# The mixing stage of a complex-valued tower: the interaction product with three real products, one state at a time

## The chip, the cores and the metric

The kernel runs on 1 core of one Trainium2 chip. The metric is the device time of one execution in microseconds. Engines are named PE (TensorE), DVE (VectorE), ACT (ScalarE), POOL (GpSimd) and SP (SyncE, which issues most transfers).

## What is computed

The kernel computes a whole recommendation tower for 1024 samples. A complex encoder gives each sample N = 4 states of D = 512 complex numbers; attention over the four states (8 heads) gives `out_r` and `out_i`. The change concerns what follows, cut to its core:

```python
attn_r = out_r @ Wo_r.T + bo_r
attn_i = out_i @ Wo_i.T + bo_i
R = einsum('bnd,ned->bne', attn_r, int_Wr) - einsum('bnd,ned->bne', attn_i, int_Wi)
I = einsum('bnd,ned->bne', attn_r, int_Wi) + einsum('bnd,ned->bne', attn_i, int_Wr)
```

`int_Wr` and `int_Wi` are 512 x 512 for each of the four states. The last stage then weighs the states with the cosine of their phase difference and a gathered strength, measures, and runs a small dense network.

## The kernel before, in words

Four stages follow each other, each a block with its own semaphores: encoder, attention (`attention_stage`), mixing (`mixing_stage`), top. Every engine runs its own program in order; what one makes and another uses is handed over by a semaphore, and a wait in front of an instruction holds all that stands behind it on that engine. Stages pass data through HBM: `attended` from attention to mixing, `mixed` from mixing to top.

Products are in full precision by parts: each operand is split into a high and a low part, and `mm3` (lines 35 to 40) issues three matmuls, high by high, high by low, low by high. ACT makes the high part, DVE or POOL the low one as the difference (`low_part`, line 43). A matmul here is 128 x 128 stationary with 512 moving columns. D is cut into DT = 4 chunks of 128, the samples into BT = 8 tiles of 128.

Attention works on a tile and half of the heads at a time. SP stores each head's output, real and imaginary, 128 KB each (lines 468 to 470): in `attended[tile, real/imaginary, row, state, sample]` a row of a tile is 2 KB in one piece.

The mixing stage (from line 928) goes through two pairs of states (NP = 2), and for each pair through four steps (STEPS) of two tiles (T = 2), eight steps in all. One step:

- SP loads `o_raw` for the pair and both tiles (`load_o`, lines 997 to 1006), 16 transfers of 128 KB. It waits until DVE has made `ot_lo` of the step before. The weights come in 256 KB pieces through eight raw slots (`load_w`): eight of `w_o`, 16 of `w_int` for a pair of states.
- ACT and DVE split `o_raw` to `ot_hi` and `ot_lo` (lines 1061, 1111), a step ahead, between the products of the step before.
- PE makes the output projection (lines 1139 to 1151): first the four chunks of the real part, then four of the imaginary, 12 matmuls each, into three banks of PSUM (`wo_ps`). A bank is free when `at_lo` of the output three before is made.
- ACT adds the bias and rounds to `at_hi` (line 1074), DVE makes `at_lo` (line 1117).
- PE waits for all eight `at_lo` (line 1152), and then makes for each of the four pairs of state and tile (G = 4) three accumulations: real by real, imaginary by imaginary, and the two crossed products in one (lines 1153 to 1172), 48 matmuls in four banks (`ri_ps`).
- ACT copies the first (line 1085) and the third (line 1087) to `ri_out`, DVE subtracts the second from the first (line 1127), and ACT issues the store of 512 KB to `mixed` (line 1091).

ACT casts the pieces of `w_int` (line 1035, `split_w_high`) in the first step of a pair, two in front of each bias, and POOL makes their low parts (line 1049). On POOL the 32 gathers of the strengths (line 1044) stand between the pieces of the first pair and those of the second. The steps in the middle of a pair are loops (`Fori`); the first and last are written out. `recurrent_tower` (line 1790) calls the stages and lays out `attended` (line 1795).

Of the kernel before, what the change touches and what calls it, by code (L numbers as in the profile page):

```python
# [6 lines left out]
ALU = mybir.AluOpType  # L7
# [9 lines left out]
P = 128  # L17
B = 1024
# [332 lines left out]
def attention_stage(nc, s_dram, w_qkv, b_qk, b_v, mask_dram, ident_dram, o_dram):  # L351
# [16 lines left out]
    with ExitStack() as ctx:  # L368
# [76 lines left out]
        def _(sp):  # L445
# [482 lines left out]
def mixing_stage(nc, o_dram, w_o, b_o, w_int, r_dram, ids, tables, idx, strength):  # L928

    T, NP = 2, 2
    STEPS = BT // T
    COLS = NP * T * P
    G = NP * T  # L940
    WO_BANKS, RI_BANKS = 3, 4
    RAW = 8
    RI = 3

    with ExitStack() as ctx:
# [7 lines left out]
        wi_hi, wi_lo = sb("wi_hi", [P, NP, 2, DT, D], F32R), sb("wi_lo", [P, NP, 2, DT, D], F32R)  # L953
        w_raw = sb("mix_w_raw", [P, RAW, D], F32)
# [3 lines left out]
        at_hi, at_lo = sb("at_hi", [P, 2, DT, COLS], F32R), sb("at_lo", [P, 2, DT, COLS], F32R)  # L958
# [3 lines left out]
        ri_ps = ctx.enter_context(nc.psum_tensor("ri_ps", [P, RI_BANKS, D], F32))  # L962

        consts_in = sem("mix_consts_in")
        w_in = [sem(f"mix_w_in_{slot}") for slot in range(RAW)]
        ids_in, gathered = sem("ids_in"), sem("gathered")
        w_hi_made, w_lo_made = sem("mix_w_hi_made"), sem("mix_w_lo_made")
# [3 lines left out]
        ri_done, r1_out, r_out, i_out = sem("ri_done"), sem("r1_out"), sem("r_out"), sem("i_out")  # L971
        r_stored = [sem("r_stored_0"), sem("r_stored_1")]


        WO_PIECES, WI_PIECES = 2 * DT, NP * 2 * DT

        def w_piece(i):
            if i < WO_PIECES:
                return [t[:].rearrange("p a b n -> p (a b) n")[:, i] for t in (wo_hi, wo_lo)]
            return [t[:].rearrange("p a b c n -> p (a b c) n")[:, (i - WO_PIECES) % WI_PIECES]  # L980
                    for t in (wi_hi, wi_lo)]

        def w_source(i):
            if i < WO_PIECES:
                return w_o[:, i]
            return w_int[:, i - WO_PIECES]

        FIRST = WO_PIECES + WI_PIECES
        TOTAL = FIRST + WI_PIECES

        block = ctx.enter_context(nc.Block())

        @block.sync
        def _(sp):
            sp.dma_start(bo[:], b_o).then_inc(consts_in, 16)

            def load_o(pair, step, nth):

                for ri in range(2):
                    if not isinstance(nth, int) or nth > 0:  # L1000
                        sp.wait_ge(ot_lo_made, ((nth - 1) * 2 + ri + 1) * DT)
                    for t in range(T):
                        for et in range(DT):
                            src = o_dram[step * T + t, ri, et * P:(et + 1) * P, pair * NP:(pair + 1) * NP]
                            to = o_raw[:, ri, et].rearrange("p (n t b) -> p t n b", n=NP, t=T)[:, t]
                            sp.dma_start(to, src).then_inc(o_in[ri], 16)

            def load_w(i):
                if i >= RAW:
                    sp.wait_ge(w_lo_made, i - RAW + 1)  # L1010
                sp.dma_start(w_raw[:, i % RAW], w_source(i)).then_inc(w_in[i % RAW], 16)

            load_o(0, 0, 0)
            for i in range(FIRST):
                load_w(i)
            sp.dma_start(idx[:], ids).then_inc(ids_in, 16)
            with sp.Fori(1, STEPS) as step:
                load_o(0, step, step)
            for i in range(FIRST, FIRST + RAW):
                load_w(i)  # L1020
            load_o(1, 0, STEPS)
            for i in range(FIRST + RAW, TOTAL):
                load_w(i)
            with sp.Fori(1, STEPS) as step:
                load_o(1, step, step + STEPS)
            for slot in range(2):
                sp.wait_ge(r_stored[slot], 16 * 2 * STEPS * G // 2)

        def split_w_high(act, i):
            act.wait_ge(w_in[i % RAW], 16 * (i // RAW + 1))  # L1030
            if i >= FIRST:

                groups = (i - FIRST) // (2 * DT) * T + T
                act.wait_ge(ri_done, ((STEPS - 1) * G + groups) * RI)
            nc.scalar.copy(w_piece(i)[0], w_raw[:, i % RAW]).then_inc(w_hi_made, 1)

        @block.gpsimd
        def _(pool):
            for i in range(TOTAL):
                if i == FIRST:  # L1040
# [7 lines left out]
                pool.wait_ge(w_hi_made, i + 1)  # L1048
                low_part(nc.gpsimd, w_piece(i)[1], w_raw[:, i % RAW], w_piece(i)[0]).then_inc(w_lo_made, 1)
# [3 lines left out]
        def _(act):  # L1053
            act.wait_ge(consts_in, 16)

            def high_of_out(nth, part):
                ri, et = part // DT, part % DT
                act.wait_ge(o_in[ri], 16 * T * DT * (nth + 1))
                if not isinstance(nth, int) or nth > 0:
                    act.wait_ge(wo_done, nth * 2 * DT)  # L1060
                nc.scalar.copy(ot_hi[:, ri, et], o_raw[:, ri, et]).then_inc(ot_hi_made, 1)

            def step_body(pair, step, pieces=(), following=True):

                nth = pair * STEPS + step
                for ri in range(2):
                    for dt in range(DT):
                        part = ri * DT + dt
                        for i in pieces[part * len(pieces) // 8:(part + 1) * len(pieces) // 8]:
                            split_w_high(act, i)  # L1070
                        act.wait_ge(wo_done, nth * 2 * DT + part + 1)
                        if not isinstance(nth, int) or nth > 0:
                            act.wait_ge(ri_done, nth * G * RI)
                        nc.scalar.activation(at_hi[:, ri, dt], wo_ps[:, (ri * DT + dt) % WO_BANKS], ACT.Identity,
                                             bias=bo[:, ri, dt:dt + 1]).then_inc(at_hi_made, 1)
                for g in range(G):
                    if following:
                        high_of_out(nth + 1, 2 * g)
                        high_of_out(nth + 1, 2 * g + 1)
                    i = nth * G + g  # L1080
                    slot = g % 2
                    act.wait_ge(ri_done, i * RI + 1)
                    if not isinstance(nth, int) or nth * G + g >= 2:
                        act.wait_ge(r_stored[slot], 16 * (nth * G // 2 + g // 2))
                    nc.scalar.copy(ri_out[:, slot, 0], ri_ps[:, (RI * g) % RI_BANKS]).then_inc(r1_out, 1)
# [7 lines left out]
            for part in range(2 * DT):  # L1093
                split_w_high(act, part)
                high_of_out(0, part)
# [769 lines left out]
```

## Time and profile before

| | us |
|---|---|
| median of 3 runs | 3407.15 |
| lowest and highest of them | 3407.06, 3408.08 |
| the profiled execution, its own time | 3404.11 |
| span of its trace (first to last instruction) | 3402.3 |
| mean granted TensorE clock | 0.961 of full speed |

All times in the rows below count from the start of the span. The page gives a summary of one execution; the other views are answers from its trace. In a row of the timeline the first number is the start, the second the length, both in us; what stands in brackets is the idle time of the engine before it and who ended it. A row in a group of instructions gives a mean in ns of one. Matmuls are pipelined, so their lengths overlap, and their ends are modelled.

### The profile page before, as it was taken

The numbers are of one execution on the slowest core, as the hardware profiler recorded it, in microseconds if no ns is written. First come the engines' busy times: TensorE is split into PE (matmuls) and PEld (weight loads), VectorE is DVE, ScalarE is ACT, GpSimd is POOL, SyncE is SP. The second block draws the span as 40 slices with busy tenths as digits, with TensorE's granted clock in tenths as the row PEclk, the third lists the DMA queues.
The fourth block names the chain that finished last, engine by engine and source line by source line (L and its number), as shares of the span: only waits on it lengthen the run. The fifth ranks groups of instructions, "written<-read, shape, count | busy, mean of one in ns | idle before, by whom it ended". The sixth has DMA issues, their size and how long they took to land. (4 is left out here: it accounts for less than half of the span.)

```text
span 3402.3 us, 46190 instructions
## 1 busy us (share of the span) xinstructions
PE 3109.2 (91%) x14800; PEld 2563.8 (75%) x14800; DVE 1363.4 (40%) x1582; ACT 1440.3 (42%) x2247; POOL 1324.3 (39%) x978
## 2 busy tenths in 40 slices
PE   8999999999999999988999999997999999347776
PEld 6888888877888888867888888885777777235555
DVE  1014433001014332006666666664211221599994
ACT  3224646223234545225655655664212321345443
POOL 4444445444444444442322532234300200366671
PEclk9999999999999999998999999998999999668889
DMA  4332333432333333333222322214221310320100
GB/s 149 96 109 93 96 120 130 161 123 85 96 109 96 98 115 127 121 124 103 69 57 66 93 66 52 71 40 136 71 92 49 99 49 37 109 75 31 53 31 7
DMA packets 225831, 297.77 MB, mean 88 GB/s; under 512 B 20176, under 2 KB 122960, under 8 KB 223568
## 3 DMA queue, kind: packets, MB, share of 16 engines
q1 hardware_dynamic: 209744, 260.89, 25.5%
q10 hardware_dynamic: 14976, 35.66, 2.8%
q8 instruction: 54, 0.88, 0.1%
q0 software_dynamic: 1024, 0.07, 0.1%
q14 instruction: 33, 0.27, 0.0%
HBM read 244.11 MB, written 52.43 MB: 87 GB/s over the span
## 5 line engine op out<-in xcount | busy, mean ns | idle before, releaser
L45 POOL TENSOR_TENSOR w_lo<-w_raw,w_hi 128x512 fp32r<-128x512 f32 x548 | 715.1, 1308 | 803.1 <-ACT w_hi L181 802.9
L181 ACT CAST w_hi<-w_raw 128x512 fp32r<-128x512 f32 x548 | 339.5, 623 | 852.8 <-PE enc_mm L40 834.3
L38 PE MATMUL enc_mm<-x_hi,w_hi 128*128 128x512 f32 x1664 | 651.5, 392 | 22.2 <-DVE x_lo L45 21.8
L40 PE MATMUL enc_mm<-x_hi,w_lo 128*128 128x512 f32 x1664 | 649.2, 390 | 0.0
L39 PE MATMUL enc_mm<-x_lo,w_hi 128*128 128x512 f32 x1664 | 649.2, 390 | 0.0
L38 PEld LDWEIGHTS enc_mm<-x_hi,w_hi 128*128 128x128 f32 x1664 | 313.5, 188 | 89.0 <-DVE x_lo L45 22.2
L39 PEld LDWEIGHTS enc_mm<-x_lo,w_hi 128*128 128x128 f32 x1664 | 313.5, 188 | 65.8 <-issue 1.0
L40 PEld LDWEIGHTS enc_mm<-x_hi,w_lo 128*128 128x128 f32 x1664 | 313.3, 188 | 65.2
L45 POOL TENSOR_TENSOR s_lo<-s_raw,s_hi 128x512 fp32r<-128x512 f32 x128 | 161.5, 1293 | 511.2 <-ACT s_hi L525 511.2
L38 PE MATMUL proj_ps<-s_hi,wq_hi 128*128 128x512 f32 x512 | 207.8, 406 | 18.6 <-DMA att_ident<-ident 18.6
L38 PE MATMUL ri_ps<-wi_hi,at_hi 128*128 128x512 f32 x512 | 203.3, 397 | 13.7 <-DVE at_lo L1117 13.7
L40 PE MATMUL ri_ps<-wi_hi,at_lo 128*128 128x512 f32 x512 | 202.7, 396 | 0.0
L39 PE MATMUL ri_ps<-wi_lo,at_hi 128*128 128x512 f32 x512 | 202.6, 396 | 0.0
L40 PE MATMUL proj_ps<-s_hi,wq_lo 128*128 128x512 f32 x512 | 201.2, 393 | 0.0
L38 PE MATMUL enc_mm<-h_hi,w_hi 128*128 128x512 f32 x512 | 201.0, 393 | 0.0
L39 PE MATMUL proj_ps<-s_lo,wq_hi 128*128 128x512 f32 x512 | 200.7, 392 | 0.0
L40 PE MATMUL enc_mm<-h_hi,w_lo 128*128 128x512 f32 x512 | 199.4, 389 | 0.0
L39 PE MATMUL enc_mm<-h_lo,w_hi 128*128 128x512 f32 x512 | 199.3, 389 | 0.0
L287 DVE TENSOR_TENSOR acc<-acc,norm 128x512 f32<-128x512 f32 x64 | 86.7, 1354 | 209.8 <-ACT norm L187 209.8
L303 DVE TENSOR_TENSOR acc<-acc,pre_r 128x512 f32<-128x512 f32 x32 | 31.8, 994 | 307.0 <-ACT pre_r L203 307.0
L38 PE MATMUL proj_ps<-wq_hi,s_hi 128*128 128x256 f32 x512 | 145.2, 284 | 0.0
L39 PE MATMUL proj_ps<-wq_lo,s_hi 128*128 128x256 f32 x512 | 145.1, 283 | 0.0
(205 smaller groups left out, 6124.7 us busy)
## 6 DMA issues: line engine op xcount, KB each, us to landing
w_raw<-w_enc SPq DMA_DIRECT2D x548, 256.0 KB, 2.7
s_raw<-s_both SPq DMA_DIRECT2D x128, 256.0 KB, 3.7
s_both<-s_out ACTq DMA_DIRECT2D x64, 256.0 KB, 2.2
attended<-o_sb SPq DMA_DIRECT2D x128, 128.0 KB, 2.3
o_raw<-attended SPq DMA_DIRECT2D x128, 128.0 KB, 2.5
mixed<-ri_out ACTq DMA_DIRECT2D x32, 512.0 KB, 2.6
states<-mixed SPq DMA_DIRECT2D x8, 2048.0 KB, 7.9
pre_i<-xT SPq DMA_DIRECT2D x8, 1024.0 KB, 10.5
```

The lines of the kernel that those rows point to most:

```text
L38: nc.tensor.matmul(out, w_hi, x_hi, start=start, stop=False, **more)
L39: nc.tensor.matmul(out, w_hi, x_lo, start=False, stop=False, **more)
L40: return nc.tensor.matmul(out, w_lo, x_hi, start=False, stop=stop, **more)
L45: return engine.tensor_tensor(lo, full, hi.bitcast(F32), ALU.subtract)
L181: nc.scalar.copy(w_hi[:, ch], w_raw[:, ch]).then_inc(w_hi_made, 1)
L287: nc.vector.tensor_tensor(acc2[:], acc2[:], norm[:, 0], ALU.add).then_inc(sq_summed, 1)
L303: nc.vector.tensor_tensor(acc[:], acc[:], pre[ENC[g]][:, f, :], ALU.add).then_inc(summed, 1)
```

## The change

The interaction is computed with three real products instead of four. With W = Wr + i Wi and a = ar + i ai, the kernel makes K1 = (ar + ai) Wr, K2 = ar (Wi - Wr) and K3 = ai (Wr + Wi); the results are I = K1 + K2 and R = K1 - K3.

- The stage works on one state at a time in steps of T = 4 tiles: two steps per state, eight in all, with 512 columns as before. Each state and tile has three products of 12 matmuls, in the order K2, K3, K1, in five banks (`k_ps`).
- The weights of a state come as four chunks of Wr and four of Wi. POOL makes Wr + Wi (`w_sum`, two slots) and, in place, Wi - Wr (`combine`), and the low parts of both; ACT casts the three high parts; DVE makes the low part of Wr. The order on POOL is written out. They are made in the first step of each state, ACT's casts standing in front of the biases.
- The operand ar + ai is made by ACT (`both`, the bias added a second time in single precision), completed by DVE from the imaginary bank, and split by ACT and DVE.
- The output projection alternates real and imaginary, chunk by chunk. PE no longer waits for all `at_lo` at once: the first product waits for the real parts, the second for the imaginary, the third for the sum.
- The result is made by two operations on DVE after ACT has copied K1; before, ACT made two copies and DVE one operation.
- `attended` is laid out as [real/imaginary, state, row, sample]. Attention's stores write runs of 512 B; mixing loads a step in eight transfers of 256 KB with runs of 2 KB.
- At the start SP loads the first piece of `w_o` ahead of `o_raw`. All steps are written out, without loops.

The diff, cut to its core:

```diff
                 for ri in range(2):
-                    sp.dma_start(o_dram[c, ri, head * HD:(head + 1) * HD],
-                                 o_sb[ri * HD:(ri + 1) * HD, h % 2]).then_inc(o_stored[h % 2], 16)
+                    to = o_dram[ri, :, head * HD:(head + 1) * HD, bass.ds(c * P, P)].rearrange("n d b -> d n b")
+                    sp.dma_start(to, o_sb[ri * HD:(ri + 1) * HD, h % 2]).then_inc(o_stored[h % 2], 16)
...
-    T, NP = 2, 2
-    STEPS = BT // T
-    COLS = NP * T * P
-    G = NP * T
-    WO_BANKS, RI_BANKS = 3, 4
-    RAW = 8
-    RI = 3
+    T = 4
+    HALF = BT // T
+    STEPS = N * HALF
+    COLS = T * P
+    WO_BANKS, K_BANKS = 3, 5
+    PARTS = 2 * DT
+    DIF, SUM, RE = 0, 1, 2
+    OF_R, OF_I, OF_SUM = 0, 1, 2
...
+            def load_o(step):
+                n, half = step // HALF, step % HALF
+                for ri in range(2):
+                    for et in range(DT):
+                        if step:
+                            sp.wait_ge(ot_lo_made, (step - 1) * PARTS + ri * DT + et + 1)
+                        src = o_dram[ri, n, et * P:(et + 1) * P, half * COLS:(half + 1) * COLS]
+                        sp.dma_start(o_raw[:, ri, et], src).then_inc(o_in[ri], 16)
+            def load_wo(i):
+                sp.dma_start(w_raw[:, i], w_o[:, i]).then_inc(w_in[i], 16)
+            def load_wi(n, dt):
+                for m in range(2):
+                    slot = 2 * dt + m
+                    if n == 0:
+                        sp.wait_ge(wo_lo_made, slot + 1)
+                    elif m == 0:
+                        sp.wait_ge(combined, 8 * (n - 1) + 2 * dt + 2)
+                        sp.wait_ge(re_lo_made, 4 * (n - 1) + dt + 1)
+                    else:
+                        sp.wait_ge(dif_lo_made, 4 * (n - 1) + dt + 1)
+                    sp.dma_start(w_raw[:, slot], w_int[:, (2 * n + m) * DT + dt]).then_inc(w_in[slot], 16)
...
+            load_wo(0)
+            load_o(0)
+            for i in range(1, PARTS):
+                load_wo(i)
             sp.dma_start(idx[:], ids).then_inc(ids_in, 16)
-            with sp.Fori(1, STEPS) as step:
-                load_o(0, step, step)
-            for i in range(FIRST, FIRST + RAW):
-                load_w(i)
-            load_o(1, 0, STEPS)
-            for i in range(FIRST + RAW, TOTAL):
-                load_w(i)
-            with sp.Fori(1, STEPS) as step:
-                load_o(1, step, step + STEPS)
+            for dt in range(DT):
+                load_wi(0, dt)
+            for step in range(1, STEPS):
+                load_o(step)
+                if step % HALF == 1 and step // HALF + 1 < N:
+                    for dt in range(DT):
+                        load_wi(step // HALF + 1, dt)
...
+            def combine(n, dt):
+                nth = 4 * n + dt
+                for m in range(2):
+                    pool.wait_ge(w_in[2 * dt + m], 16 * (n + 2))
+                if nth >= 2:
+                    pool.wait_ge(sum_lo_made, nth - 1)
+                re, im = w_raw[:, 2 * dt], w_raw[:, 2 * dt + 1]
+                nc.gpsimd.tensor_tensor(w_sum[:, dt % 2], re, im, ALU.add).then_inc(combined, 1)
+                pool.wait_ge(combined, 2 * nth + 1)
+                nc.gpsimd.tensor_tensor(im, im, re, ALU.subtract).then_inc(combined, 1)
...
+            for i in range(PARTS):
+                pool.wait_ge(wo_hi_made, i + 1)
+                low_part(nc.gpsimd, wo_lo[:, i // DT, i % DT], w_raw[:, i], wo_hi[:, i // DT, i % DT]
+                         ).then_inc(wo_lo_made, 1)
+            for n in range(N):
+                combine(n, 0)
+                combine(n, 1)
+                low_of_dif(n, 0)
+                low_of_dif(n, 1)
+                low_of_sum(n, 0)
+                low_of_sum(n, 1)
+                combine(n, 2)
+                low_of_dif(n, 2)
+                combine(n, 3)
+                low_of_dif(n, 3)
+                low_of_sum(n, 2)
+                low_of_sum(n, 3)
+                if n == 0:
...
+            def high_of_wi(n, dt):
+                if n:
+                    act.wait_ge(k_done, 3 * T * HALF * n)
+                act.wait_ge(combined, 8 * n + 2 * dt + 2)
+                nc.scalar.copy(wi_hi[:, DIF, dt], w_raw[:, 2 * dt + 1]).then_inc(wi_hi_made, 1)
+                nc.scalar.copy(wi_hi[:, SUM, dt], w_sum[:, dt % 2]).then_inc(wi_hi_made, 1)
+                nc.scalar.copy(wi_hi[:, RE, dt], w_raw[:, 2 * dt]).then_inc(wi_hi_made, 1)
...
+            def attn_high(step, dt, ri):
+                j = step * PARTS + 2 * dt + ri
+                act.wait_ge(wo_done, j + 1)
+                if step:
+                    act.wait_ge(k_done, 3 * T * step)
+                bank = wo_ps[:, j % WO_BANKS]
+                nc.scalar.activation(at_hi[:, ri, dt], bank, ACT.Identity,
+                                     bias=bo[:, ri, dt:dt + 1]).then_inc(at_hi_made, 1)
+                if ri == 0:
+                    if step or dt:
+                        act.wait_ge(both_lo_made, step * DT + dt)
+                    nc.scalar.activation(both[:], bank, ACT.Identity, bias=bo[:, ri, dt:dt + 1]).then_inc(at_hi_made, 1)
+            def both_high(step, dt):
+                act.wait_ge(both_made, step * DT + dt + 1)
+                nc.scalar.copy(at_hi[:, OF_SUM, dt], both[:]).then_inc(both_hi_made, 1)
...
+            for step in range(STEPS):
+                n, half = step // HALF, step % HALF
+                for dt in range(DT):
+                    if half == 0:
+                        high_of_wi(n, dt)
+                    attn_high(step, dt, 0)
+                    attn_high(step, dt, 1)
+                    both_high(step, dt)
+                for t in range(T):
+                    if step + 1 < STEPS:
+                        high_of_out(step + 1, 2 * t)
+                        high_of_out(step + 1, 2 * t + 1)
+                    k1_to_sbuf(step * T + t)
+                    store(step * T + t)
...
+            def attn_low(step, dt, ri):
+                j = step * PARTS + 2 * dt + ri
+                bank = wo_ps[:, j % WO_BANKS]
+                dve.wait_ge(at_hi_made, 3 * (step * DT + dt) + 2 + ri)
+                if ri:
+                    nc.vector.scalar_tensor_tensor(both[:], bank, bo[:, ri, dt:dt + 1], both[:],
+                                                   ALU.add, ALU.add).then_inc(both_made, 1)
+                nc.vector.scalar_tensor_tensor(at_lo[:, ri, dt], bank, bo[:, ri, dt:dt + 1],
+                                               at_hi[:, ri, dt].bitcast(F32),
+                                               ALU.add, ALU.subtract).then_inc(at_lo_made, 1)
+            def both_low(step, dt):
+                dve.wait_ge(both_hi_made, step * DT + dt + 1)
+                low_part(nc.vector, at_lo[:, OF_SUM, dt], both[:], at_hi[:, OF_SUM, dt]).then_inc(both_lo_made, 1)
+            def combine(i):
+                dve.wait_ge(k1_out, i + 1)
+                out = ri_out[:, i % 2]
+                nc.vector.tensor_tensor(out[:, 1], out[:, 0], k_bank(i, 0), ALU.add).then_inc(i_out, 1)
+                dve.wait_ge(i_out, i + 1)
+                nc.vector.tensor_tensor(out[:, 0], out[:, 0], k_bank(i, 1), ALU.subtract).then_inc(r_out, 1)
...
+            for step in range(STEPS):
+                n, half = step // HALF, step % HALF
+                for dt in range(DT):
+                    attn_low(step, dt, 0)
+                    attn_low(step, dt, 1)
+                    both_low(step, dt)
+                    if half == 0:
+                        low_of_re(n, dt)
+                for t in range(T):
+                    if step + 1 < STEPS:
+                        low_of_out(step + 1, 2 * t)
+                        low_of_out(step + 1, 2 * t + 1)
+                    combine(step * T + t)
...
+            def bank_free(i, q):
+                before = 3 * i + q - K_BANKS
+                if before >= 0:
+                    pe.wait_ge((i_out, r_out, k1_out)[before % 3], before // 3 + 1)
+            def product(step, t, q):
+                i, n = step * T + t, step // HALF
+                of, w, w_ready = ((OF_R, DIF, dif_lo_made), (OF_I, SUM, sum_lo_made), (OF_SUM, RE, re_lo_made))[q]
+                bank_free(i, q)
+                if t == 0:
+                    if of == OF_SUM:
+                        pe.wait_ge(both_lo_made, (step + 1) * DT)
+                    else:
+                        pe.wait_ge(at_lo_made, (step + 1) * PARTS - 1 + of)
+                cols = slice(t * P, (t + 1) * P)
+                for dt in range(DT):
+                    if t == 0 and step % HALF == 0:
+                        pe.wait_ge(w_ready, 4 * n + dt + 1)
+                    mm = mm3(nc, k_bank(i, q), (at_hi[:, of, dt, cols], at_lo[:, of, dt, cols]),
+                             (wi_hi[:, w, dt], wi_lo[:, w, dt]), dt == 0, dt == DT - 1)
+                mm.then_inc(k_done, 1)
+            for step in range(STEPS):
+                for dt in range(DT):
+                    attn_out(step, dt, 0)
+                    attn_out(step, dt, 1)
+                for t in range(T):
+                    for q in range(3):
+                        product(step, t, q)
...
-    attended = nc.dram_tensor("attended", (BT, 2, D, N, P), F32).ap()
+    attended = nc.dram_tensor("attended", (2, N, D, B), F32).ap()
```

## Rows read from the trace of the kernel before

**Rows 1.** The page: its first line.
```profile
span 3402.3 us, 46190 instructions
```

**Rows 2.** Busy time, instructions (x) and granted clock by window: the mixing stage.
```profile
core 0: us, PE busy (x) PEld busy (x) DVE busy (x) ACT busy (x) POOL busy (x), PEclk, DMA share, GB/s
2352.70:2381.06 28.36, 26.07 (x96) 18.93 (x97) 17.55 (x15) 19.93 (x36) 28.36 (x21) 0.90 0.70 200
2381.06:2910.30 529.24, 517.15 (x2208) 414.42 (x2208) 101.06 (x144) 115.02 (x191) 54.83 (x51) 1.00 0.20 65
```

**Rows 3.** Groups, mixing window: busy us, mean ns, idle before, releaser.
```profile
L38 PE MATMUL ri_ps<-wi_hi,at_hi 128*128 128x512 f32 x512 | 203.3, 397 | 13.7 <-DVE at_lo L1117 13.7
...
L38 PE MATMUL wo_ps<-ot_hi,wo_hi 128*128 128x512 f32 x256 | 102.9, 402 | 21.1 <-DVE ot_lo L45 20.4 <-DVE at_lo L1117 0.6
```

**Rows 4.** Timeline (start us, us) of PE: step 0 and step 1.
```profile
2381.87 0.40 PE L38 MATMUL ri_ps<-wi_hi,at_hi 128*128 128x512 f32 x1
...
2448.13 0.40 PE L40 MATMUL wo_ps<-ot_hi,wo_lo 128*128 128x512 f32 x1
2450.28 0.48 PE L38 MATMUL ri_ps<-wi_hi,at_hi 128*128 128x512 f32 x1 [1.75 <-DVE at_lo L1117]
```

**Rows 5.** Timeline of ACT and DVE at the same boundary.
```profile
2448.57 0.69 ACT L1074 ACTIVATE at_hi<-wo_ps,bo 128x512 fp32r<-128x512 f32 x1 [2.11 <-PE wo_ps L40]
...
2449.29 0.75 DVE L1117 SCALAR_TENSOR_TENSOR at_lo<-wo_ps,bo,at_hi 128x512 fp32r<-128x512 f32 x1 [2.05 <-ACT at_hi L1074]
```

**Rows 6.** Instructions of one tile: min/median/max ns, first and last start.
```profile
L1074 ACT ACTIVATE at_hi<-wo_ps,bo x64: 680/688/690, 2359.5 to 2863.7; 128x512 fp32r<-128x512 f32 x64
L1117 DVE SCALAR_TENSOR_TENSOR at_lo<-wo_ps,bo,at_hi x64: 734/751/752, 2364.4 to 2864.4; 128x512 fp32r<-128x512 f32 x64
...
L1061 ACT CAST ot_hi<-o_raw x64: 607/617/622, 2350.7 to 2831.9; 128x512 fp32r<-128x512 f32 x64
L45 DVE TENSOR_TENSOR ot_lo<-o_raw,ot_hi x64: 679/686/1990, 2351.4 to 2832.6; 128x512 fp32r<-128x512 f32 x64
...
L45 POOL TENSOR_TENSOR wi_lo<-mix_w_raw,wi_hi x32: 1268/1300/1730, 2363.9 to 2655.9; 128x512 fp32r<-128x512 f32 x32
...
L1381 POOL TENSOR_TENSOR inv<-sq x32: 1250/1708/2263, 2923.3 to 3285.0; 128x512 f32<-128x512 f32 x32
...
L1127 DVE TENSOR_TENSOR ri_out<-ri_out,ri_ps x32: 686/689/690, 2387.0 to 2904.8; 128x512 f32<-128x512 f32 x32
L1087 ACT COPY ri_out<-ri_ps x32: 585/585/588, 2392.6 to 2910.3; 128x512 f32<-128x512 f32 x32
```

**Rows 7.** Timeline around the start of the stage: SP, ACT, POOL, PE.
```profile
2337.83 8.11 SPq L1006 DMA_DIRECT2D o_raw<-attended  x16
2345.98 3.82 SPq L1011 DMA_DIRECT2D mix_w_raw<-w_o  x8
...
2350.14 0.62 ACT L1035 CAST wo_hi<-mix_w_raw 128x512 fp32r<-128x512 f32 x1 [16.09 <-DMA mix_w_raw<-w_o]
...
2357.95 0.61 ACT L1061 CAST ot_hi<-o_raw 128x512 fp32r<-128x512 f32 x1
...
2350.84 13.13 POOL L45 TENSOR_TENSOR wo_lo<-mix_w_raw,wo_hi 128x512 fp32r<-128x512 f32 x8 [25.27 <-ACT wo_hi L1035]
2363.92 20.49 POOL L45 TENSOR_TENSOR wi_lo<-mix_w_raw,wi_hi 128x512 fp32r<-128x512 f32 x16
...
2381.06 0.50 PE L38 MATMUL ri_ps<-wi_hi,at_hi 128*128 128x512 f32 x1 [1.56 <-DVE at_lo L1117]
```

**Rows 8.** Windows at the stage start, columns as in rows 2, then GB/s.
```profile
2340.00:2344.00 4.00, 0.00 (x0) 0.00 (x0) 0.00 (x0) 0.00 (x0) 0.00 (x0) 0.50 0.88 245
...
2352.00:2358.40 6.40, 5.57 (x11) 3.03 (x12) 6.40 (x5) 6.40 (x13) 6.40 (x5) 0.50 0.82 261
```

**Rows 9.** DMA issues: KB each, median us from issue to landing.
```profile
s_raw<-s_both SPq DMA_DIRECT2D x128, 256.0 KB, 3.7
...
attended<-o_sb SPq DMA_DIRECT2D x128, 128.0 KB, 2.3
```

More of the change, by code:

```diff
@@ L994, in _ @@
         def _(sp):
-            sp.dma_start(bo[:], b_o).then_inc(consts_in, 16)
[L997 to L1006, printed above, removed]
@@ L1053, in _ @@
         def _(act):
-            act.wait_ge(consts_in, 16)
[L1056 to L1085, printed above, removed]
-                    act.wait_ge(ri_done, i * RI + 3)
-                    nc.scalar.copy(ri_out[:, slot, 1], ri_ps[:, (RI * g + 2) % RI_BANKS]).then_inc(i_out, 1)
-                    act.wait_ge(r_out, i + 1)
-                    act.wait_ge(i_out, i + 1)
-                    n, t = g // T, g % T
-                    act.dma_start(r_dram[step * T + t, :, pair * NP + n], ri_out[:, slot]).then_inc(r_stored[slot], 16)
@@ L1093, in _, with high_of_wo @@
-            for part in range(2 * DT):
-                split_w_high(act, part)
-                high_of_out(0, part)
-            step_body(0, 0, range(WO_PIECES, FIRST))
-            with act.Fori(1, STEPS) as step:
-                step_body(0, step)
-            step_body(1, 0, range(FIRST, TOTAL))
-            with act.Fori(1, STEPS - 1) as step:
-                step_body(1, step)
-            step_body(1, STEPS - 1, following=False)
+            def high_of_wo(i):
+                act.wait_ge(w_in[i], 16)
+                nc.scalar.copy(wo_hi[:, i // DT, i % DT], w_raw[:, i]).then_inc(wo_hi_made, 1)
@@ new lines, in high_of_wi, with high_of_out @@
+            def high_of_wi(n, dt):
[5 more added lines that the diff above has]
+                nc.scalar.copy(wi_hi[:, RE, dt], w_raw[:, 2 * dt]).then_inc(wi_hi_made, 1)
+            def high_of_out(step, part):
+                ri, et = part // DT, part % DT
+                act.wait_ge(o_in[ri], 16 * DT * (step + 1))
+                if step:
+                    act.wait_ge(wo_done, step * PARTS)
+                nc.scalar.copy(ot_hi[:, ri, et], o_raw[:, ri, et]).then_inc(ot_hi_made, 1)
@@ new lines, in _ @@
+            act.wait_ge(consts_in, 16)
+            for part in range(PARTS):
+                high_of_wo(part)
+                high_of_out(0, part)
+            for step in range(STEPS):
[12 more added lines that the diff above has]
+                    store(step * T + t)
@@ L1130, in _, with low_of_out, low_of_re @@
-            for part in range(2 * DT):
-                low_of_out(0, part)
-            with dve.Fori(0, 2 * STEPS - 1) as nth:
-                step_body(nth)
-            step_body(2 * STEPS - 1, following=False)
+            def low_of_out(step, part):
+                ri, et = part // DT, part % DT
+                dve.wait_ge(ot_hi_made, step * PARTS + part + 1)
+                low_part(nc.vector, ot_lo[:, ri, et], o_raw[:, ri, et], ot_hi[:, ri, et]).then_inc(ot_lo_made, 1)
+            def low_of_re(n, dt):
+                dve.wait_ge(wi_hi_made, 12 * n + 3 * dt + RE + 1)
+                low_part(nc.vector, wi_lo[:, RE, dt], w_raw[:, 2 * dt], wi_hi[:, RE, dt]).then_inc(re_lo_made, 1)
@@ new lines, in _ @@
+            dve.wait_ge(consts_in, 16)
+            for part in range(PARTS):
+                low_of_out(0, part)
+            for step in range(STEPS):
+                n, half = step // HALF, step % HALF
+                for dt in range(DT):
[9 more added lines that the diff above has]
+                    combine(step * T + t)
@@ L1174, in _, with attn_out @@
[L1174 to L1179 removed]
+            def attn_out(step, dt, ri):
+                j = step * PARTS + 2 * dt + ri
+                if j >= WO_BANKS:
+                    pe.wait_ge(at_lo_made, j - WO_BANKS + 1)
+                for et in range(DT):
+                    if dt == 0:
+                        pe.wait_ge(ot_lo_made, step * PARTS + ri * DT + et + 1)
+                        if step == 0:
+                            pe.wait_ge(wo_lo_made, ri * DT + et + 1)
+                    cols = slice(dt * P, (dt + 1) * P)
+                    mm = mm3(nc, wo_ps[:, j % WO_BANKS], (wo_hi[:, ri, et, cols], wo_lo[:, ri, et, cols]),
+                             (ot_hi[:, ri, et], ot_lo[:, ri, et]), et == 0, et == DT - 1)
+                mm.then_inc(wo_done, 1)
```

129 lines of the change are left out of this document (33 added, 96 removed).

## The prediction

> **What bounds the kernel now.** I read the views in this order. The first line of the page gives the profiled span of 3402.3 us [rows 1]; the execution's own time is 3404.11 us, so 1.8 us lie around the span, and it stands 3.0 us below the median of the three runs, 3407.15 us. I make the sum against 3404.1 and add 3.0 at the end. Busy time by window then shows the mixing stage: 28.4 us from TensorE's (PE's) first matmul to its first interaction product, and 529.2 us from there to its last, with PE at the full granted clock and busy for 517 of them, while VectorE (DVE) has 101, ScalarE (ACT) 115 and GpSimd (POOL) 55 [rows 2]. PE is the bound and the others have room. The groups show what PE does: three kinds of matmul with 512 executions each make 1536 for the interaction (32 pairs of state and tile, four real products of four chunks, three matmuls each), and 3 times 256 make 768 for the output projection [rows 3]. The mean of 397 ns is not what one costs, since they overlap. What one costs is its pitch in the timeline: from the fourth matmul of step 0's products to the last projection matmul of step 1 are 284 pitches in 66.26 us, 0.2333 us each [rows 4]. Twelve matmuls, one bank, thus take 2.80 us.
>
> The rest is a stall at each step boundary. The products may start only when the last `at_lo` is made: the last projection matmul starts at 2448.13, ACT's bias at 2448.57, DVE's low part at 2449.29, and the product at 2450.28 [rows 4, 5]. That is 2.15 us, less one pitch, and about 0.1 for the first matmul after a wait: 2.0 us. Seven such boundaries explain the window: 2207 pitches are 514.9 us of 529 [rows 2]. The wait view alone puts 13.7 us on eight of them [rows 3].
>
> **The change, part by part.**
>
> *Matmuls removed.* Three products for four: 32 times 12 fewer, 384 at 0.2333 us [rows 4], 89.6 us on the engine that bounds the stage. The form (128x128 stationary, 512 moving) and the projection's count stay. Against this price stands a rule of the Trainium skill, "TensorE: Matmul & The Clock Gate", Back-to-back issue gap: 512 columns at the full clock follow each other after N/2.4 plus 2.5 ns, 216 ns. By it the saving would be an estimated 83 us; the trace does not agree, each matmul here comes 233 ns after the last, and the trace decides.
>
> *Boundaries of the four odd steps (1, 3, 5, 7), where no weights are prepared.* The first product now needs only `at_lo` of the real part, made while PE does the last 2.80 us bank. The second needs the imaginary one: from the last matmul's start 0.44 to ACT, 0.72 to DVE, 0.7 for the new sum (priced as `at_lo`, its nearest row), 0.75 for `at_lo`: 2.6 us [rows 5, 6]. The first product covers it, as it ends at 0.23 + 2.80 = 3.03. The third needs the sum's low part, another 0.6 on ACT and 0.7 on DVE, 4.0 us at most against 5.8. All hidden, the nearest with 0.4 us to spare. Gain 4 x 2.0 = 8.0 us.
>
> *Boundaries of the even steps 2, 4, 6, where a state's weights are prepared.* Here every engine's queue counts. Let 0 be the end of the last product. ACT still copies K1 and waits for DVE's two 0.69 us operations before its store, so it is free at about 2.2. It now casts three weight chunks (0.52 us apart; 15 intervals in 7.81 us [rows 7]) ahead of each pair of bias operations, and those casts wait for POOL's `combined`. POOL has two sums of the new state ready a step ahead (its loads are asked for a step, 240 matmuls or 56 us, ahead). Its second low part waits for ACT's casts of chunk 1, at about 8.4; low, low, low, sum, difference at 1.30 us each [rows 6] bring `combined` of chunk 2 to 14.9. ACT's casts then end at 16.5, its bias and `both` at 17.7, its half of the sum at 19.8; `combined` of chunk 3 is there at 19.5, so ACT casts until 21.4 and has `at_hi` and `both` at 22.6. DVE has four or five operations per chunk, with low_re in front of the next `at_lo`, and ends `at_lo` of the last real part at about 23.8. PE's eight banks take 22.4, so it stands 1.5 us. Where POOL and DVE meet, both slow down, which the next paragraph prices; with that it is up to 2.5. I take 2.0, as much as is lost there now: no gain, no loss.
>
> *Port sharing.* DVE's `ot_lo` takes 0.686 us as a rule and up to 1.99, and POOL's `wi_lo` 1.30 and up to 1.73 [rows 6]; eight `wo_lo` beside eight `ot_lo` at the start took 13.13 us, 1.64 each [rows 7]. DVE's operations on a PSUM bank stay at 0.75 all the same [rows 6]. A state now takes 16 POOL operations where eight stood, and DVE has two operations per chunk with both inputs in SBUF. Per even step some eight meetings at 0.35 to 1.3 us of delay each, partly beside PE's work. The Trainium skill, "SBUF — State Buffer", Who interferes with whom, has it that the pair of ports is held by one of the two for a whole instruction while the other blocks fully, when DVE has two SBUF inputs and GpSimd reads; the maxima agree. The full price is a rival below.
>
> *First step.* Now PE starts at 2352.70 and its products at 2381.06 [rows 2, 7]. `o_raw` (2.1 MB) lies ahead of the first weight chunk, and ACT starts at 2350.14. The new order lets chunk 0 and the real half in first, but chunk 1 still lies behind all of `o_raw` at some 245 GB/s [rows 8], so I take only 1 us for it: POOL's eight lows end at 2362.9 for 2363.92. Then ACT's first bias waits behind POOL's first sum and difference (2.6), three casts (1.6), bias and `both` (1.2), DVE (0.8): PE, which has three banks and would go on at about 2366, starts its fourth output at 2369.2. Five outputs (14.0) and the ring of the even steps, drawn out to 3.2 us by POOL that has nothing ready ahead, put the first product at 2386.4, 5.3 us later than before. Bounds: 3 if DVE and POOL meet rarely, 10 if the granted clock, at half until 2358.4 [rows 8], stays low over the new waits. POOL's gathers move behind this and nobody waits for them in this stage.
>
> *End.* The last pair's K1 copy (0.59) is followed by two DVE operations of 0.69 [rows 6] where only a copy was: 1.5 us more.
>
> *Attended rows.* Each 128 KB store now goes out in runs of 512 B where it had 2 KB. Nearest rows: 2.3 us to landing for that store, 3.7 for a 256 KB load in 512 B runs [rows 9]. SP issues as many; within the attention stage the double buffer covers 1.4 us. At its end, where ACT waits for a slot and the next stage for the last store, it costs 0 to 2.8 us; I take 0.2, nearer the 128 KB row. The loads are half as many with longer runs, a step ahead.
>
> *Loops written out.* Nearest row: the window's 529.2 less 514.9 and 14.0 leaves 0.3 us for all loop turns [rows 2]. Zero; and the written-out step 0 shows no gap of its own.
>
> Sum: -89.6 - 8.0 + 0 + 5.3 + 1.5 + 0.2 = **-90.6 us**, 3313.5 for the profiled execution, 3316.5 for the median.
>
> **Rivals.**
> A. *The ring of POOL, ACT and DVE sets the pace of the even steps.* For it: ACT's bias stands behind casts that wait for POOL, DVE's `at_lo` behind low_re, and the rows' maxima (1.99, 1.73). Against: PE has three banks of slack. If four chunks take 28 us for 22.4, it costs 5 to 6 us more per state, 20 in all, -70: 3337.
> B. *Everything is hidden, the first step too*: -89.6 - 14.0 + 1.5 = -102: 3305. Against it stands the order on ACT.
> C. *Slower than before: a state's weights are prepared in full view.* Place: ACT's in-order queue at each of the four changes of state. If casts, sums and lows ran one after the other with PE standing, each change would cost 16 x 1.30 for POOL, 12 x 0.52 for ACT and some 3 for a load, 30 us, 120 in all: 3316.5 + 120 = 3437, 29 us slower than now. It decides from 90.6 / 4 = 23 us of standing per change. Against it: two chunks are ready ahead and PE has 22.4 us of projection that needs none of it.
> D. *It does not do what it says*: the count would show 1536 interaction matmuls still; the diff leaves no room for it.
>
> **How the numbers follow.** The forecast has 0.6, A 0.2, B 0.14, cases between A and C 0.03, C as a loss 0.02, no change 0.01. The range reaches from a little below B, 3303, to A, 3337. About 0.2%, 7 us, is what a measurement of this kernel can tell from no change. Faster 0.96, same 0.02, slower 0.02.
>
> **What would show it.** Interaction matmuls 3 x 384; pitch still 0.233; no idle of PE before the products of steps 1, 3, 5, 7; 1.5 to 2.5 us before those of 2, 4, 6; in step 0 a wait of about 3 us before the fourth output; the last interaction matmul starting at about 2818 us for 2910 (the start of the span being common). Waits over 5 us per state, on `at_lo` behind casts, would speak for A. A pitch above 0.24, or an attention stage longer by over 3 us, would make the sum wrong at a place I priced at nothing.

## The result, and the profile after

The changed kernel takes 3319.76 us, median of four runs (3315.15 to 3321.72), against 3407.11 for the kernel before in the same comparison: a ratio of 0.9746 (95% interval 0.9731 to 0.976), 87.4 us less. Run once more beside later experiments it took 3317.36 against 3406.22, 88.9 us less. The forecast was 3316.5. The profiled execution took 3315.15, its span 3313.0 for 3402.3.

The changed kernel's matmuls in the mixing stage (groups by form: busy us, mean ns, idle before) answer to [rows 3]:

```profile
L38 PE MATMUL k_ps<-wi_hi,at_hi 128*128 128x512 f32 x384 | 152.2, 396 | 7.1 <-issue 5.3 <-DVE at_lo L1158 1.7
...
L38 PE MATMUL wo_ps<-ot_hi,wo_hi 128*128 128x512 f32 x256 | 103.6, 405 | 24.4 <-DVE ot_lo L45 21.9 <-DVE at_lo L1158 2.4
```

There are 384 executions per kind where there were 512, at nearly the same mean (396 ns for 397). The idle time before products is 7.1 us for 13.7. Its busy time by window answers to [rows 2], and shows the stage's two parts and the top stage:

```profile
core 0: us, PE busy (x) PEld busy (x) DVE busy (x) ACT busy (x) POOL busy (x), PEclk, DMA share, GB/s
2348.00:2386.20 38.20, 28.32 (x96) 19.41 (x96) 26.11 (x24) 22.76 (x41) 32.01 (x22) 0.85 0.58 183
2386.20:2817.95 431.75, 426.36 (x1824) 341.86 (x1824) 188.18 (x246) 139.83 (x236) 100.61 (x82) 1.00 0.23 80
2817.95:3313.00 495.05, 314.59 (x1089) 216.78 (x1088) 400.13 (x364) 216.79 (x387) 276.68 (x147) 0.80 0.15 51
```

PE makes 1824 matmuls from the first product on, for 2208. DVE and POOL have almost doubled their work and still are far from the bound: 188 and 101 us busy of 432. PE's timeline shows every wait of over 1 us from step 0's fourth output on:

```profile
2368.70 0.50 PE L38 MATMUL wo_ps<-ot_hi,wo_hi 128*128 128x512 f32 x1 [2.39 <-DVE at_lo L1158]
...
2386.24 0.50 PE L38 MATMUL k_ps<-wi_hi,at_hi 128*128 128x512 f32 x1 [1.73 <-DVE at_lo L1158]
...
2500.28 0.47 PE L38 MATMUL k_ps<-wi_hi,at_hi 128*128 128x512 f32 x1 [1.79 <-issue]
...
2614.30 0.47 PE L38 MATMUL k_ps<-wi_hi,at_hi 128*128 128x512 f32 x1 [1.78 <-issue]
...
2728.30 0.47 PE L38 MATMUL k_ps<-wi_hi,at_hi 128*128 128x512 f32 x1 [1.77 <-issue]
```

The products of the odd steps are missing from the list: they no longer wait. Those of steps 2, 4, 6 wait as long as before. "Issue" hides who released them; the other engines' timeline at 2500 tells:

```profile
2491.75 0.62 ACT L1080 CAST wi_hi<-mix_w_raw 128x512 fp32r<-128x512 f32 x1 [2.29 <-POOL mix_w_raw L1033]
...
2496.58 0.61 ACT L1080 CAST wi_hi<-mix_w_raw 128x512 fp32r<-128x512 f32 x1
2497.10 0.61 ACT L1081 CAST wi_hi<-mix_w_sum 128x512 fp32r<-128x512 f32 x1
2497.62 0.61 ACT L1082 CAST wi_hi<-mix_w_raw 128x512 fp32r<-128x512 f32 x1
2498.14 0.68 ACT L1097 ACTIVATE at_hi<-wo_ps,bo 128x512 fp32r<-128x512 f32 x1
2498.72 0.67 ACT L1102 ACTIVATE at_both<-wo_ps,bo 128x512 f32<-128x512 f32 x1
...
2497.32 1.79 DVE L45 TENSOR_TENSOR wi_lo<-mix_w_raw,wi_hi 128x512 fp32r<-128x512 f32 x1
2499.43 0.75 DVE L1158 SCALAR_TENSOR_TENSOR at_lo<-wo_ps,bo,at_hi 128x512 fp32r<-128x512 f32 x1 [0.32 <-ACT at_both L1102]
```

DVE makes the last real `at_lo` at 2499.43, right after ACT's `at_both`, which stands behind three casts, and those behind a wait of 2.3 us for POOL. The product follows its end at 2500.2. So the chain is closed by ACT, though DVE was free only 0.3 us earlier.

### The profile page after: what moved, and what is told of

Its sections match the earlier page's. It is cut to its first block and busy times, and to the rows that moved or that the text cites. A ratio compares the mean times of both kernels' runs of the same rounds, so it can differ in the third digit from the quotient of the medians.

```text
span 3313.0 us, 44846 instructions
## 1 busy us (share of the span) xinstructions
PE 3024.7 (91%) x14416; PEld 2493.9 (75%) x14416; DVE 1460.4 (44%) x1694; ACT 1467.1 (44%) x2295; POOL 1372.7 (41%) x1010
## 5 line engine op out<-in xcount | busy, mean ns | idle before, releaser
L38 PE MATMUL k_ps<-wi_hi,at_hi 128*128 128x512 f32 x384 | 152.2, 396 | 7.1 <-issue 5.3
L40 PE MATMUL k_ps<-wi_hi,at_lo 128*128 128x512 f32 x384 | 151.9, 396 | 0.0
L39 PE MATMUL k_ps<-wi_lo,at_hi 128*128 128x512 f32 x384 | 151.8, 395 | 0.0
L40 PE MATMUL proj_ps<-wq_hi,s_lo 128*128 128x256 f32 x512 | 144.9, 283 | 0.0
```

The source lines that it names most:

```text
L38: nc.tensor.matmul(out, w_hi, x_hi, start=start, stop=False, **more)
L39: nc.tensor.matmul(out, w_hi, x_lo, start=False, stop=False, **more)
L40: return nc.tensor.matmul(out, w_lo, x_hi, start=False, stop=stop, **more)
```

## The experiments

In each, the time from PE's first product to its last (431.5 us in the changed kernel, 528.9 before) and from the first projection matmul to the last product (469.8 and 557.2; "the stage" below) are read from the timeline beside the medians. They are more exact than those: over thirteen profiles the top stage, which no experiment touches, varies from 487.5 to 493.4 us. The experiments ran in three groups, each with the kernel before beside it, so medians of two groups are best compared by what each saves against that.

**The boundary, put back and taken away.** e1, in the changed kernel:

```diff
-                        pe.wait_ge(at_lo_made, (step + 1) * PARTS - 1 + of)
+                        pe.wait_ge(at_lo_made, (step + 1) * PARTS)
```

> The changed kernel, but the first product of each step waits for all eight at_lo again, as the kernel before did. Theory (a step boundary costs what lies between the last projection matmul and the last at_lo, and the change hides it on odd steps): PE stands before the products of steps 1, 3, 5, 7 for 0.44 + 0.72 + 0.70 + 0.75 less one pitch of 0.23 and plus 0.1, 2.5 us each, 10 in all; in steps 2, 4, 6 the last imaginary at_lo ends 1.33 us after the last real one, 1.3 each, and 1.3 in step 0: together +15 us. Rival (the wait is covered otherwise, or its cost comes back as a shorter wait at the second product): within 3 us of the changed kernel.

3336.1 us, 16.3 above the changed kernel (71.7 saved for 87.4, so 15.7 by the savings); from first to last product 450.3 us, 18.8 more. The waits before the products of odd steps are 2.31 us where there were none, those of even steps 3.09 for 1.78. An odd boundary costs 2.5 us (the wait and a slower first matmul), an even one 1.3 more: 4 x 2.5 + 3 x 1.3 = 14. The rest, 4.8 us, goes with three falls of the granted clock, below.

e2, in the kernel before:

```diff
-                pe.wait_ge(at_lo_made, (nth + 1) * 2 * DT)
+                pe.wait_ge(at_lo_made, nth * 2 * DT + DT)
...
+                        if g == 0 and q == 1:
+                            pe.wait_ge(at_lo_made, (nth + 1) * 2 * DT)
```

> The kernel before, with the wait for all eight at_lo split: the real by real product waits for the four real ones, the imaginary by imaginary one for all. Nothing else of the change. Theory: each of the eight boundaries loses its stall of about 2.0 us, as the first product (2.80 us) covers the last at_lo (1.95 us after the last projection matmul starts): -16 us, 3391. Rival (the first products are held by their bank or by ACT, which is still busy, so that the stall moves on to the second product): -0 to -5 us.

3390.2 against 3407.77, ratio 0.9953 (0.994 to 0.9967). The stage from its first matmul takes 541.6 us, 15.6 less, and no wait of over 0.3 us stands before any product. From first to last product it is 515.0 us, which is 2207 pitches and nothing else. The boundary gain can be had in three lines, without the change.

**The matmuls.** e3:

```diff
-                for dt in range(DT):
+                for dt in list(range(DT)) * (2 if of == OF_SUM else 1):
```

> The changed kernel, with the K1 product made twice into the same bank (the second time from the start, so the outputs are the same): 384 more matmuls, as many as the change took away, with nothing else moved. Theory (PE's pitch of 0.2333 us bounds the stage outside the boundaries, at this count as well): +89.6 us against the changed kernel. Rival (another engine or the evacuation of banks sets a part of the pace with three products, so that some of these matmuls are hidden): less than +80 us.

3407.53 us, the time of the kernel before (ratio 0.9999, 0.999 to 1.0008). From first to last product it takes 521.05 us, 89.6 more than the changed kernel, 0.2332 us per matmul. So all 384 matmuls had counted in full, and no other engine held the stage back between boundaries. That the total is that of the kernel before says something else: what the rest of the change gains at the boundaries, 7.8 us, and what it costs at the start and the end, 7.2 us, nearly cancel.

**The rows of `attended`.** e4 stores and lays them out as before, and loads:

```diff
-                        src = o_dram[ri, n, et * P:(et + 1) * P, half * COLS:(half + 1) * COLS]
-                        sp.dma_start(o_raw[:, ri, et], src).then_inc(o_in[ri], 16)
+                        src = o_dram[half * T:(half + 1) * T, ri, et * P:(et + 1) * P, n].rearrange("t d b -> d t b")
+                        to = o_raw[:, ri, et].rearrange("p (t b) -> p t b", t=T)
+                        sp.dma_start(to, src).then_inc(o_in[ri], 16)
```

> The changed kernel with the attended rows as before: stores in runs of 2 KB, and the loads of a step as eight transfers of 256 KB in runs of 512 B. Theory (the layout of the rows matters only at the end of attention and at the start of mixing): the attention stage ends 0.8 us sooner, as the store lands in 2.3 and not 2.6 us; the real half of o_raw comes later, by 0 to 2 us, but the first projection waits for the second weight chunk anyway; in all -1 to +1 us. Rival (runs of 512 B at the loads hold back every step): more than +3 us.

3319.83 us, no difference. The trace has two that nearly cancel. From attention's last matmul to the next stage's first transfer (`bo`) it is 6.75 us in the changed kernel and 5.38 in e4, as before (5.33); from there to the first product 48.0 and 48.9. (In e4's profile the clock also fell at the products of step 0, for 1.5 us more behind them.) The DMA issues of the changed kernel, then SP's timeline of the changed kernel and of e4:

```profile
attended<-o_sb SPq DMA_DIRECT2D x128, 128.0 KB, 2.6
o_raw<-attended SPq DMA_DIRECT2D x64, 256.0 KB, 3.3
```

```profile
2338.22 0.36 SPq L1005 DMA_DIRECT2D bo<-b_o  x1
2338.64 0.43 SPq L991 DMA_DIRECT2D mix_w_raw<-w_o  x1
2339.11 3.90 SPq L988 DMA_DIRECT2D o_raw<-attended  x8
```

```profile
2338.75 0.36 SPq L1006 DMA_DIRECT2D bo<-b_o  x1
2339.16 0.42 SPq L992 DMA_DIRECT2D mix_w_raw<-w_o  x1
2339.63 5.87 SPq L989 DMA_DIRECT2D o_raw<-attended  x8
```

**The ring of the even steps, and step 0.** e5, on ACT:

```diff
-                    if half == 0:
+                    if half == 0 and n:
                         high_of_wi(n, dt)
...
                     both_high(step, dt)
+                    if half == 0 and n == 0:
+                        high_of_wi(n, dt)
```

> The changed kernel; in step 0 alone ACT makes a chunk's three weight casts behind its biases and its half of the sum, no longer in front. Theory (in step 0 PE's fourth output waits because ACT's first bias stands behind casts that wait for POOL's first sum and difference): the wait of 2.4 us before the fourth output goes, the projection ends at about 2380 for 2384.3, but POOL's low part of the last difference then ends at about 2385 and holds the fourth chunk of the first product: -3 us. Rival (POOL's chain sets the start of the products whatever ACT does): 0 to -1 us.

3314.14 against 3406.48, 92.3 saved for the changed kernel's 87.4 and 88.9. From the first projection matmul to the first product it is 34.8 us for 38.3, the 3 us expected and a little more. The stage as a whole was no shorter in the profile (469.7 us): the clock fell twice, at the products of step 0 and of step 2.

e6, POOL's order:

```diff
-                low_of_dif(n, 1)
                 low_of_sum(n, 0)
-                low_of_sum(n, 1)
                 combine(n, 2)
-                low_of_dif(n, 2)
+                low_of_dif(n, 1)
+                low_of_sum(n, 1)
                 combine(n, 3)
+                low_of_dif(n, 2)
                 low_of_dif(n, 3)
```

> The changed kernel with POOL's order changed: low difference 0, low sum 0, sum and difference of chunk 2, low difference 1, low sum 1, sum and difference of chunk 3, then the rest. Theory (the stall before the products of even steps comes from ACT's casts of chunk 2, which wait 2.3 us for POOL's difference): these are then ready 6 us sooner, the stalls of steps 2, 4, 6 fall from 2.0 to 0.5 us each and step 0's products start 2.7 us sooner: -7 us. Rival (DVE, with the low part of the real weights in front of the next at_lo, or the port shared with POOL, holds them): 0 to -2 us.

3308.22 against 3406.48, ratio 0.9711 (0.9698 to 0.9724). From first projection matmul to last product 462.6 us, 7.2 less, as expected: 2.4 in front of the first product and 4.8 behind it. The waits of steps 2, 4, 6 are gone (0.5 was expected). One of over 0.3 us is left before products in PE's timeline, at step 0:

```profile
2382.91 0.50 PE L38 MATMUL k_ps<-wi_hi,at_hi 128*128 128x512 f32 x1 [0.88 <-DVE at_lo L1158]
```

e7 (the counts that wait for `combined` are raised to match):

```diff
                 nc.gpsimd.tensor_tensor(w_sum[:, dt % 2], re, im, ALU.add).then_inc(combined, 1)
+                pool.wait_ge(combined, 3 * nth + 1)
+                nc.gpsimd.tensor_tensor(w_sum[:, dt % 2], re, im, ALU.add).then_inc(combined, 1)
```

> The changed kernel with POOL's sum of each chunk made twice: one more POOL operation of 1.3 us per chunk, four per state. Theory (the even steps are held by POOL's sum and difference of chunks 2 and 3 through ACT's queue): each even step's stall grows by 2.5 us and step 0 by 5 us: +12 us. Rival (POOL has room and the even steps are held by DVE or by ACT's own work): less than +3 us.

3332.11 against 3406.48, 13.0 more than the changed kernel (74.4 saved for 87.4). The waits before the products of even steps are 3.0 us for 1.8, and a second one of 1.4 appears inside their projection: 2.7 per step for 2.5 expected. The first product is 4.2 us later counted from the first projection matmul (5 expected). In the profile the stage is 17.5 us longer and not 12, as the clock fell at the products of steps 0, 2 and 6. POOL's sum and difference are on the path of the even steps.

e8, on DVE:

```diff
                     both_low(step, dt)
-                    if half == 0:
-                        low_of_re(n, dt)
+                if half == 0:
+                    for dt in range(DT):
+                        low_of_re(n, dt)
```

> The changed kernel with DVE's low parts of the real weights (1.78 us each beside POOL) made after the chunks' at_lo and not between them. Theory (the last at_lo of an even step starts as soon as ACT has made its input; DVE is free by then): 0, within 1.5 us. Rival (DVE's operations beside POOL set the pace of the even steps): the stalls of steps 2, 4, 6 fall by more than 1 us each, -4 us or more.

The low part of the real weights now takes 0.68 us in place of 1.78, but the waits of steps 2, 4, 6 fall only from 1.78 to 1.45 us, the stage to 468.8, 1.0 less. The median is 3315.43 against 3406.48, 91.1 saved: by it alone the gain would be 2 to 4 us, within what the runs of one kernel spread. DVE beside POOL is slowed, but this operation does not set the pace.

**A better version.** e9 has e6 and e8, and on ACT:

```diff
-                    if half == 0:
+                    if half == 0 and step + dt:
                         high_of_wi(n, dt)
...
                     both_high(step, dt)
+                    if step + dt == 0:
+                        high_of_wi(n, dt)
```

> The changed kernel with three edits that the runs before speak for: POOL's order as in e6, DVE's low parts of the real weights last as in e8, and in step 0 ACT's casts of chunk 0 alone behind the first biases. Theory (e6 took 7.1 us from the stage and left a wait of 2.4 us before step 0's fourth output and 0.9 us before its products, both from ACT's queue): the time from the first projection matmul to the last product, 469.7 us in the changed kernel and 462.6 in e6, falls to about 460.6. Rival (in step 0 POOL's chain then sets the start of the products): 462 to 463, as in e6.

3309.36 against 3406.22, from first projection matmul to last product 462.8, as the rival had it. The wait before the fourth output is gone, but 2.5 us stand before the products instead: ACT's last casts wait for POOL at 2379.07, and the clock then fell, which cost another 1.3 us. Without that fall it would be 461.5, between the two, so the number alone does not decide; this wait of ACT for POOL speaks for the rival:

```profile
2379.07 0.62 ACT L1080 CAST wi_hi<-mix_w_raw 128x512 fp32r<-128x512 f32 x1 [0.86 <-POOL mix_w_raw L1033]
```

e10 adds another order of loads at the start (`load_o` takes the halves it is to load):

```diff
-            load_o(0)
-            for i in range(1, PARTS):
+            load_o(0, [0])
+            for i in range(1, DT):
+                load_wo(i)
+            load_o(0, [1])
+            for i in range(DT, PARTS):
                 load_wo(i)
```

> e9 with the loads at the start in another order: weight chunk 0, the real half of o_raw, weight chunks 1 to 3, the imaginary half, weight chunks 4 to 7. Theory (PE waits 2.8 us for its second chunk because weight chunk 1 lands behind all 2.1 MB of o_raw, and POOL's eight low parts begin that much later): the low parts end some 3 us sooner counted from the first transfer, and the products start 3 us sooner than in e9: -3 us against e9. Rival (POOL and DVE alternating on their shared operations set the pace, or the imaginary half is then late): 0 to -1 us.

3306.36 against 3406.22, ratio 0.9708 (0.9695 to 0.9721), 3.0 less than e9 and the lowest median of all; its interval overlaps e6's, but its stage of 458.8 us is also 3.7 shorter than e6's. It is 3.9 shorter than e9's, 1.3 of it the clock. POOL's second low part starts 5.3 us after its first for 8.2 in e9.

**The changed kernel once more.** e11, without an edit.

> The changed kernel itself, once more, beside e9 and e10. Expected: its time of before, 3319.8 us, within 3 us; from the first projection matmul to the last product 469.7 us, plus 1.5 us for each place where the granted clock falls, if it falls.

3317.36 us; 469.7 from first projection matmul to last product, with no fall of the clock in between. (The first profile of this kernel had one in step 0; see the last section.) Against e10, run beside it, e10 is 11.0 us faster.

## Why the prediction was right, step by step

| term | forecast | measured |
|---|---|---|
| matmuls, 384 | -89.6 | -89.6 (e3, the same number put back) |
| odd steps' boundaries | -8.0 | no wait there; with the term above -97.6 forecast, -97.4 read |
| even steps' boundaries | 0, at 2.0 each | 1.78 us of wait for 1.75 |
| start: to the first product | +5.3 and 0.2 | +5.8, counted from attention's last matmul |
| end | +1.5 | +1.4 (last matmul to the first transfer of the top stage: 5.58 us for 4.20) |
| sum | -90.6 | -90.2; the span -89.3, the medians -87.4 and -88.9 |

The 528.9 us from first to last product became 431.5. Attention ended 0.6 us sooner by chance and the top stage ran 1.5 longer, inside its spread of six; these two lead from -90.2 to the span's -89.3. The loops written out and the order of loads at the start had no experiment with the old form; the sum leaves nothing for the first, and the second lies within the start's term.

*The pitch.* It stayed at 0.233 us. The rule of the Trainium skill, "TensorE: Matmul & The Clock Gate", Back-to-back issue gap, weighed in the prediction, would have given an estimated 83 us; e3's 89.6 stands against it. The section calls those 216 ns an isolated gap and gives 131 ns for a sustained stream of weight loads and matmuls, an estimated 50 us here, which the prediction did not say; the measured 233 ns agrees with neither.

*The even steps.* The chain that was worked out, ACT's queue behind POOL's sum and difference of chunk 2, is the one the trace shows (2.29 us of wait), and e6 and e7 move the stall both ways by about what it says. The 2.0 us taken for it, 1.78 of waiting and the slow first matmul, was right, and so was the mechanism. Rival A, the ring setting the pace at 5 us per state more, fell: the wait is 1.78 us, and e8 shows that DVE's low part of the real weights costs 0.3 of it.

*Step 0.* The fourth output was forecast at 2369.2 and started at 2368.70; the first product at 2386.4 and 2386.24. That it fits so well is luck, for two errors cancel. From the stage's first transfer to the first product it is 4.4 us more than before, where 5.3 were forecast: POOL's eight low parts ended at 2361.9 and not 2362.9, since the first was made alone during the wait for chunk 1. And the end of attention took 1.4 us more than before and not 0.2.

*Attended rows.* This is the term that was most mis-sized: 0.2 was taken inside bounds of 0 to 2.8. The store in runs of 512 B lands in 2.6 us for 2.3 [rows 9], eight of them are issued in a row at the stage's end, and e4 shows 1.4 us there, of which 0.9 comes back at the loads. How one store's 0.3 us becomes 1.4 was not looked into.

*Port sharing.* DVE's low part of the real weights takes 1.78 us beside POOL, its `at_lo` from the sum 0.69 alone. The rule of the Trainium skill, "SBUF — State Buffer", Who interferes with whom, agrees; its full price did not fall due, as e8 takes 1.1 us from each of these operations and gains 0.3 us a state.

*The other side.* Rival C, weights prepared in full view, would have shown PE standing over 20 us per state; it stood 1.8.

## What to carry to other kernels

Where PE bounds a stage, price a change by the pitch in the timeline times the count, not by mean or busy time, and then walk each boundary with all in-order queues; here the first was exact to a microsecond, and so were the waits of the boundaries. The start of the stage was not: there two errors of about 1 us cancelled. A first product that needs only early operands can hide the whole chain that brings the last operands out of PSUM, and that alone is worth trying before an algebraic change: e2's three lines took 17.6 us. When engines hand weights round in a ring, order the producer by when the in-order consumer asks, not by kind.

## What was not expected

The granted clock falls at short waits, sometimes. In e5 it did so after a wait of 1.77 us, as long as those that left it alone in the changed kernel:

```profile
2497.34 0.48 PE L38 MATMUL k_ps<-wi_hi,at_hi 128*128 128x512 f32 x1 [1.77 <-issue]
...
2498.18 0.63 PE L38 MATMUL k_ps<-wi_hi,at_hi 128*128 128x512 f32 x1
2498.60 0.63 PE L39 MATMUL k_ps<-wi_lo,at_hi 128*128 128x512 f32 x1
...
2501.53 0.40 PE L40 MATMUL k_ps<-wi_hi,at_lo 128*128 128x512 f32 x1
```

For some eight matmuls the pitch is 0.43 us and not 0.23, and the profile's granted clock is 0.50 from 2498.1 to 2501.4, the lower of its two levels (1.2 for 2.4 GHz). Its mean over six us is 0.72 (the third number from the end; columns as in the windows above):

```profile
2497.00:2503.00 6.00, 5.66 (x18) 4.52 (x19) 5.97 (x6) 1.70 (x4) 5.92 (x5) 0.72 0.27 87
```

The step takes 1.5 us longer: 115.6 us from there to the products of step 4, for 114.0 in the changed kernel. It happened at the products of three of e1's four odd steps (waits of 2.31 us) but in none of its even ones (3.09), at the products of three steps in e7, at those of step 0 in e4, and nowhere in e6, which has no wait of that kind after step 0.

The changed kernel itself shows that the same wait can go either way. Before the fourth output of step 0 PE waits 2.39 us in its first profile and 2.40 in e11. In the first the clock then fell, in e11 it did not. There it cost nothing to be seen, for both have 38.3 us from the first projection matmul to the first product: in e11 PE waits 1.3 us more further on.

So a boundary stall of 2 us costs 2.0 or 3.5 us; which of them was not foreseeable from these traces. This may be a part of why the changed kernel's runs spread over 6.6 us; no experiment settled that.
